# Unread matmuls on TensorE at two waits of a gated cross-attention and mixture-of-experts layer

**Trace summary.** How to read it: one execution, slowest core, us unless ns; L and a number is a source line. 1 busy time by engine, 2 the same in 40 slices (tenths; PEclk the granted TensorE clock), 3 DMA queues, 4 the chain that set the end, 5 groups by cost and what they waited for, 6 DMA issues and landing times.

```text
span 297.7 us, 5818 instructions; the slowest of 8 cores (291.8 to 297.7 us)
## 1 busy us (share of the span) xinstructions
PE 278.3 (93%) x2246; PEld 206.2 (69%) x2246; DVE 210.9 (71%) x474; ACT 190.4 (64%) x390; POOL 118.0 (40%) x128
## 2 busy tenths in 40 slices
PE   8969969999999999999999989999899879979994
PEld 3565848677777777776777767776556679857882
DVE  6468977888788878888879898888010257646675
ACT  1435316666666766775857775676698858957880
POOL 5469910826801841661390490230140160004321
PEclk9998987999999999999999999999999999998999
DMA  4176938103004203302400600200320000090001
GB/s 126 51 169 128 245 63 175 37 2 106 2 0 126 79 2 102 102 3 55 150 2 2 203 0 2 79 3 0 81 70 2 0 2 1 4 266 17 0 2 35
DMA packets 8694, 18.58 MB, mean 62 GB/s; under 512 B 1743, under 2 KB 4528, under 8 KB 8666
## 3 DMA queue, kind: packets, MB, share of 16 engines
q1 hardware_dynamic: 8666, 18.21, 23.9%
HBM read 11.07 MB, written 2.18 MB: 45 GB/s over the span
## 4 chain that ended last, share of the span: by engine, by line
PE 77%; DVE 9%; DMA 6%; ACT 4%; issue 2%; SPq 1%; POOL 0%; DVEq 0%; ACTq 0%; POOLq 0%
PE ps_a L486 19%; PE ps_y L521 16%; PE ps_s L452 12%; DVE max_x L958 4%; PE ps_m L452 2%; PE ps_m L676 2%; PE ps_a L609 2%; PE ps_a L613 2%; PE ps_a L610 2%; ACT probs L795 2%; DMA q<-gate_rows 2%; PE ps_a L494 2%; PE ps_s L642 2%; PE ps_s L639 2%; DMA q<-shift_t 2%
## 5 line engine op out<-in xcount | busy, mean ns | idle before, releaser
L958 DVE TENSOR_REDUCE max_x<-ps_a 128x1 f32<-128x400 f32 (+1 forms) x256 | 129.2, 567 | 25.3 <-PE ps_a L486 25.0
L795 ACT ACTIVATE probs<-ps_s 128x512 f32<-128x512 f32 (+1 forms) x209 | 105.6, 564 | 58.8 <-PE ps_s L452 42.1
L486 PE MATMUL ps_a<-kx,q 128*128 128x400 f32 (+1 forms) x256 | 98.0, 397 | 3.6 <-DMA kx<-k_parts 2.2
L486 PEld LDWEIGHTS ps_a<-kx,q 128*128 128x128 f32 x256 | 49.5, 194 | 29.5 <-DVE max_x L958 21.0
L452 PE MATMUL ps_s<-q,kx 128*128 128x256 f32 x310 | 63.3, 292 | 1.8 <-DMA q<-shift_t 1.8
L1263 POOL TENSOR_SCALAR q<-q_rows,head_mask 128x512 fp32r<-128x512 f32 (+1 forms) x32 | 46.9, 1484 | 38.7 <-DMA q_rows<-q_parts 38.7
L452 PEld LDWEIGHTS ps_s<-q,kx 128*128 128x128 f32 x310 | 55.2, 194 | 5.2 <-issue 2.7
L521 PE MATMUL ps_y<-probs,v 128*9 128x256 f32 (+1 forms) x832 | 55.4, 380 | 1.2 <-POOL probs L1274 0.8
L1274 POOL TENSOR_SCALAR_AFFINE_SELECT probs<-probs 128x512 f32<-128x512 f32 x16 | 10.2, 637 | 75.7 <-ACT probs L795 75.6
L521 PEld LDWEIGHTS ps_y<-probs,v 128*9 128x9 f32 (+1 forms) x832 | 17.2, 89 | 20.4 <-ACT probs L795 3.5
L1327 POOL TENSOR_TENSOR k_parts<-k_parts,v 128x512 f32<-128x512 f32 x6 | 10.0, 1660 | 37.9 <-DVE v L1038 37.9
(11 more groups left out here) (174 smaller groups left out, 411.9 us busy)
## 6 DMA issues: line engine op xcount, KB each, us to landing
ctx_in<-in_ffn_w SPq DMA_DIRECT2D x8, 512.0 KB, 4.3
kx<-k_rows SPq DMA_DIRECT2D x12, 232.1 KB, 3.6
kx<-k_parts SPq DMA_DIRECT2D x9, 232.1 KB, 4.8
k_rows<-probs SPq DMA_DIRECT2D x3, 512.0 KB, 6.9
q_rows<-q_parts SPq DMA_DIRECT2D x21, 64.0 KB, 2.6
q<-gate_rows SPq DMA_DIRECT2D x2, 512.0 KB, 6.7
probs<-gate_rows SPq DMA_DIRECT2D x2, 512.0 KB, 8.8
ctx_in<-in_ctx_t SPq DMA_DIRECT2D x2, 406.5 KB
```

The lines of the kernel that those rows point to most:

```text
L486: mm = pe.matmul(out[:, 0:width], q_n[:, i, CROSS, qt * P:(qt + 1) * P], kx[:, g, k0:k0 + width], start=True, stop=True)
L795: act.activation(probs[:, s % 2, i, 0:n], score_banks[score_bank(number)][:, 0:n], ACT.Exp, scale=SCALE).then_inc(exp_done, 1)
L958: nc.vector.tensor_reduce(out, src, AX_X, ALU.max).then_inc(unit_reduced, 1)
```

**Old kernel.**

| what | value |
|---|---|
| time, median of 3 runs (lowest to highest) | 299.31 us (298.68 to 299.62) |
| profiled execution: time, span of its slowest core | 299.45 us, 297.7 us (core 1) |
| spans of cores 0 to 7, us | 294.3, 297.7, 292.4, 295.6, 294.9, 293.6, 291.8, 295.6 |
| mean granted TensorE clock of cores 0 to 7 | 0.983, 0.977, 0.987, 0.970, 0.984, 0.979, 0.984, 0.981 |
| busy share: TensorE, VectorE, ScalarE, GpSimd | 93%, 71%, 64%, 40% |
| share of the chain that ended last: TensorE, VectorE, DMA | 77%, 9%, 6% |
| the bias of V added on VectorE (L1143) | starts at 18.22 us, 0.76 us |
| shift_t copied on ScalarE (L813) | starts at 40.66 us, 0.28 us |

**Reference program.**

```python
x = x + tanh(g_xattn) * xattn(layernorm(x), ctx)      # x: 16 x 256 x 128, ctx: 16 x 1601 x 64
x = x + tanh(g_ffn) * ffn(layernorm(x))

# xattn: 16 heads of 8
att  = where(causal, q @ k.T * scale, -inf);  y  = softmax(att) @ v       # own keys, 256
attc = qc @ kc.T * scale;                     y += softmax(attc) @ vc     # context keys, 1601
return y @ Wp + bp
# ffn: router silu(x @ rw1 + rb1) @ rw2 + rb2, top 2 of 8, softmax of the two;
# sum over experts of weight * (silu(x @ w1[e] + b1[e]) @ w2[e] + b2[e])
```

**Modification.** A helper waits for a semaphore and then issues `count` matmuls of the 128 x 128 identity with 512 columns in bf16 into ps_m, which nobody reads. It is called twice: with 7 before the units of job 0, once V's bias has been added (which has read ps_m), and with 11 after the five units of job 1, before the first scores, once ScalarE has copied shift_t (which has read ps_m).

```diff
+WARM_KEYS, WARM_SHIFT = 7, 11
...
+            def keep_warm(count, reader, value):
+
+                pe.wait_ge(reader, value)
+                for _ in range(count):
+                    pe.matmul(ps_m[:, :], ident_b[:, :], ident_b[:, :].unsqueeze(1).broadcast_to([P, 4, P]), start=True, stop=True)
+
...
             mm.then_inc(v_ps, 1)
 
 
+            keep_warm(WARM_KEYS, v_done, 1)
             for u in range(NU):
                 unit(0, u)
...
                 for ch in range(len(CV_AT), NCH) if u == 2 else ():
                     cv_chunk(1, ch, *s_bank[(CV_BANK + ch // 4) % BANKS])
+            keep_warm(WARM_SHIFT, shift_t_done, 1)
             for k in range(GROUP):
                 scores(0, k)
                 unit(1, EARLY - GROUP + k)
```

**Estimate beforehand.** The prediction took TensorE as nearly always busy after the shift, so gains should last to the end. It summed -0.8 + 0.3 = -0.5 us, took -0.8 us with phase luck, and forecast 298.5 us, range 296.2 to 300.6.

**Outcome.** Slower: a run takes 0.51% more time than it did.

The kernel became slower: 300.64 us (299.62 to 302.14) against 299.56 us for the kernel before on the same chip, ratio 1.0051 with a 95% interval of 1.0029 to 1.0073; the forecast range ended at 300.6 us. Timed again later, on another chip, the same change gave 1.0030 (1.0012 to 1.0048). The profiled execution took 301.56 us; its slowest core is core 2.

A forecast was written before the change was run, and what follows sets the result against it.

The forecast's parts named there:

- 0.8 us gained by the seven: First keys: half-clock stretch of about 3.4 us goes, TensorE wins about 1.5 us, of which 0.8 us counts at the shift.
- 0.3 us lost by the eleven: First shift: added work that outlasts the wait, set against matmul time saved at full clock, loses 0.3 us.
- phase luck: At the slowest core: some luck takes the forecast gain from 0.5 us to 0.8 us.
- the half-clock stretch after the first keys: About 3.4 us of TensorE at half clock behind the wait for the first keys, expected to go.
- 2.0 us of delay: Before the first scores: the eleven add 2.5 us of work, less about 0.5 us that fits into the wait.
- 1.7 us of clock won back: After the first shift: the eleven may save the second 3.4 us at half clock, worth 1.7 us of matmuls.
- The way to the slower side: Clock low for all eleven, scores start at 47.3 instead of 43.56 us, kernel ends near 301.0 us; slower had chance 0.20.

**Why the prediction was wrong.**

Forecast were 298.5 us and more likely faster; measured were 300.64 us, slower by 0.5%. The main cause, shown by taking the change apart: the eleven matmuls at the first shift cost more than the clock that they save (alone 0.68 us, give or take 0.29), and the count of added instructions costs another 0.45 us (give or take 0.28) in job 5, far behind both places. The seven at the first keys give nothing measurable (0.06 us gained, give or take 0.29). These figures are changes of the mean span of the eight cores, with half the width of a 95% interval. Together they are 1.07 us; the whole change measured 1.09 us (give or take 0.26) on the chip where it was timed again.

The forecast added up 0.8 us gained by the seven, 0.3 us lost by the eleven, nothing for the instructions, and 0.3 us more of gain as phase luck, for which it gave no row. Measured were about nothing, 0.7 us lost and 0.45 us lost; of the luck nothing shows. The largest error is the gain of the seven.

- **The seven: right mechanism, gain counted on the wrong basis.** The prediction expected the half-clock stretch after the first keys to go, and 0.8 us with it. It goes: 10 of 32 cores had it in four profiles without long unread matmuls at that place, none of 32 in four profiles with them. And it was worth something to a core that had it: in the profile of before such cores came to their first probabilities times V 41.2 to 41.4 us after the opening transposes, the others after 40.0 to 40.1 us. But whether a core has it is chance of the execution: four cores of eight in the first profile of the kernel before, one in the second. That one came earliest of its eight, after 39.5 us, since its clock did not fall again at the shift. The prediction took it as a property of the slowest core. In the first profile the slowest core was made slowest at the end: from the transposed gates to the last sum it took 37.2 us, the others 33.4 to 35.4 us. Ten of 32 times 1.2 us would still be 0.4 us; the runs show 0.06 us, give or take 0.29, and what became of the rest is open.
- **The eleven: right sign, mis-sized.** The prediction set 2.0 us of delay against 1.7 us of clock won back, a loss of 0.3 us. The delay was right: with the eleven alone the first scores start 5.2 us after the transpose instead of 3.3 us. The half-clock stretch was cut as forecast, from 6.8 to 3.4 us on nearly all cores. The term that failed is the 1.7 us: from the first scores to the first probabilities times V it took 5.4 us with the seven alone and 4.2 us with the eleven alone, so 1.2 us were won. The forecast halved all matmul time in the stretch, as if TensorE alone set the pace; at full clock eight maxima on VectorE ran there without a gap (3.94 us), and TensorE's units, 0.42 us apart at first, fell into their pace of 0.49 us. How much of the missing 0.5 us that makes was not measured.
- **The instructions: not in the sum at all.** TensorE's program arrives by DMA in 16 KB packets, and the 18 matmuls are 36 more instructions, a matmul and a weight load each. Each core works through 8 jobs, counted from 0; in job 5 a DMA lays out the query rows for job 7. There a packet that came 3.9 us after the end of job 4, when these rows had landed, came 1.1 to 1.5 us after it, while they were under way. The rows then landed 3.4 to 3.8 us after their last issue instead of 2.1 us. GpSimd spreads them before it computes rstd, VectorE waits for rstd with the maxima behind it, TensorE waits for the maxima. The step from the end of job 4 to that of job 5 took 25.4 and 26.0 us in two profiles of the change, 24.8 and 24.9 us in two of the kernel before. Eighteen matmuls of 8 columns, which hold nothing back, had it too (25.8 us); five long ones, with as much time and 20 instructions, did not (24.6 us), nor did the seven (14 instructions) or the eleven (22) alone; why the packet moves between 22 and 36 is open. So the count of instructions does it. That it is the packet, 0.9 to 1.7 us long, that delays the rows is inferred from the trace, but closely: in eight profiles the rows are late exactly where the packet is early, and on all 24 cores where it is early they land 1.1 to 1.4 us after its end, though that end varies by 2.1 us. It wasn't tried to move the packet alone. The mean steps hide part of the effect. On 16 of the 40 cores with rows on time an instruction of GpSimd came between the two with which VectorE normalises the finished batch element, and the step was 1.3 us longer for it; with late rows this happened on no core.
- **The clock of one die.** Part of the 0.5% of the first timing may not be the change: its profile has stretches at 0.81 of the clock on one die. On the second chip, where the kernel before had a lower clock on one die as well (0.973 against 0.980 in the mean), the change cost 0.3%. Whether it had that on the first chip is not known.

The way to the slower side that the prediction named, all eleven at half clock and 301.0 us, is not what happened on most cores: the clock came back while they ran (2.9 to 4.0 us for the eleven alone), and the scores were only 1.9 us late. In the second profile of the change one core of eight came near it: its clock was low for most of them (4.4 us), and its scores started 6.5 us after the transpose.

**What to carry to other kernels.**

Count an unread matmul that outlasts its wait in full, and what it saves only up to the next engine's pace: read the row at full clock for who else is already busy there. Read a chance event, such as a half-clock stretch, over all cores of more than one execution before it enters the sum for the slowest. Where instructions are added to a long unrolled stream, look at the step times of every later stage, not only at the place: a run with the same count of instructions and almost no work shows that cost by itself. A mean over cores can join two values; look at each core before taking it as a price.

**What the runs showed of the hardware that was not expected.**

Program loads can cost time without any engine waiting for its program: 36 added instructions of TensorE moved a 16 KB load by 2.4 to 2.8 us, a DMA of data landed 1.1 to 1.4 us after that load's end on each of 24 cores, and 0.45 us of mean span (give or take 0.28) went with it. The Trainium skill (Runtime: NRT & Kernel Launch, Instruction fetch mechanics) says that an engine's program is refilled in blocks of 16 KiB by a DMA queue of its own and that crossing a block is mostly hidden. The block size agrees with the 18 packets of 0.29 MB on queue q8; the cost was not hidden here.

GpSimd held VectorE up in job 5: where one of its instructions (up_lo) came between the two of VectorE that normalise the finished batch element (k_parts), the second of these took 1.45 us instead of 0.64 us and ended just after up_lo, on 16 of 16 cores. Why it waits is not shown.

TensorE showed a third level beside 0.50 and 1.00: 0.81, for 3.9 to 15.2 us at a time, with TensorE 54 to 100% busy. The Trainium skill (TensorE: Matmul & The Clock Gate, Seeing it yourself) knows a limiter that takes a whole die to 13/16 of the clock; 0.81 in the windows row agrees. That it takes the whole die agrees with two profiles of the change, with all four cores of one die at 0.81 and none of the other; in the profile of the five f32 matmuls only two cores of a die were.
